# Small heads: four value products per unit placed as two pairs

### What is the reference?

```python
scores = jnp.einsum('bhqd,bhkd->bhqk', q, k) / jnp.sqrt(jnp.asarray(hd, x.dtype))
scores = jnp.where(causal, scores, jnp.asarray(-jnp.inf, x.dtype))
attn = jax.nn.softmax(scores, axis=-1)
y = jnp.einsum('bhqk,bhkd->bhqd', attn, v)
...
y = y + jnp.einsum('bhqk,xhkd->bhqd', ascores, av)
```

### What was edited?

Key tile 2's value products move from the first step of the next unit into its second, where those of tile 3 stand, and both go behind the adapter's transposes. Tile 0's move from the fourth step of a unit into its sixth, directly ahead of tile 1's.

```diff
                         if two == 0:
                             if u.has(2):
                                 turn_pair(u, 2, 0, 0)
-                            if u.has(-1):
-                                values(u, -1, 2)
                             if u.half() and u.has(-3):
                                 final(u)
                         if two == 1:
                             if u.has(2):
                                 turn_pair(u, 2, 0, 1)
-                            if u.has(-1):
-                                values(u, -1, 3)
                             if not u.half() and u.has(-2):
                                 adapter_turn(u)
+                            if u.has(-1):
+                                values(u, -1, 2)
+                                values(u, -1, 3)
                         if two == 2:
                             if u.has(1):
                                 shift_turn(u, 0)
...
                         if two == 3:
                             if u.has(2):
                                 turn_pair(u, 2, 1, 0)
-                            if u.has():
-                                values(u, 0, 0)
...
                         if two == 5:
                             if u.has(1):
                                 shift_turn(u, 1)
                             if u.has():
+                                values(u, 0, 0)
                                 values(u, 0, 1)
```

### Where does the old version spend its time?

How to read it: one execution, slowest core, us unless ns; L and a number is a source line. 1 busy time by engine, 2 the same in 40 slices (tenths; PEclk the granted TensorE clock), 3 DMA queues, 4 the chain that set the end, 5 groups by cost and what they waited for, 6 DMA issues and landing times. The chain is left out here.

```text
span 1732.3 us, 26681 instructions
## 1 busy us (share of the span) xinstructions
PE 1603.9 (93%) x8364; PEld 1248.4 (72%) x8364; DVE 1001.3 (58%) x2614; ACT 914.6 (53%) x1881; POOL 990.0 (57%) x1156
## 2 busy tenths in 40 slices
PE   6899999998979996889999999999999999979998
PEld 4587565656667874678878787877878788767886
DVE  6651656644583237465665666666675756666235
ACT  2212767661232222677777777777777777731231
POOL 2342646530313632688777788778787787812533
PEclk9899989998989998999999999999999999989999
DMA  2200000001076643445344443534445344454934
GB/s 88 104 1 3 2 1 2 2 2 38 1 271 220 226 151 115 91 104 122 86 110 111 107 115 79 124 94 109 121 100 131 73 104 91 92 184 161 344 126 152
DMA packets 311297, 179.99 MB, mean 104 GB/s; under 512 B 281608, under 2 KB 282968, under 8 KB 308769
## 3 DMA queue, kind: packets, MB, share of 16 engines
q1 hardware_dynamic: 299360, 152.54, 31.4%
q0 software_dynamic: 11840, 26.25, 4.8%
HBM read 111.08 MB, written 22.54 MB: 77 GB/s over the span
## 5 line engine op out<-in xcount | busy, mean ns | idle before, releaser
L1381 POOL TENSOR_TENSOR st_prob<-st_prob,st_rinv 128x512 f32<-128x512 f32 x256 | 273.7, 1069 | 167.4 <-DVE st_rinv L1463 167.4
L1385 POOL TENSOR_TENSOR st_plane<-st_prob,st_plane 128x512 f16<-128x512 f32 x256 | 311.1, 1226 | 0.2
L1470 DVE TENSOR_REDUCE st_nmax<-st_score 128x1 f32<-128x512 f32 x256 | 175.3, 685 | 198.1 <-PE st_score L114 197.6
L1316 ACT ACTIVATE st_prob<-st_score,st_nmax 128x512 f32<-128x512 f32 x256 | 175.3, 685 | 82.2 <-DVE st_nmax L1470 80.3
L1300 ACT ACTIVATE st_plane<-st_prob 128x512 f16<-128x512 f32 x256 | 160.3, 626 | 108.1 <-POOL st_prob L1381 107.9
L1426 DVE CAST st_ptlo<-st_plane_t 128x512 fp32r<-128x512 f16 x256 | 175.2, 685 | 2.4 <-DMA st_plane_t<-st_plane 2.4
L1295 ACT ACTIVATE st_pthi<-st_plane_t 128x512 fp32r<-128x512 f16 x256 | 159.7, 624 | 6.8 <-DMA st_plane_t<-st_plane 6.6
L2143 DVE CUSTOM_DVE_ANT_0 st1b_dump<-st1b_score,st1b_maskrow 128x128 f32<-128x128 f32 (+3 forms) x256 | 112.8, 488 | 82.2 <-PE st1b_score L1796 56.5
L791 POOL DMA_INDIRECT st_xg<-rows,st_source x62 | 62.8, 1013 | 108.3 <-DVE st_source L979 61.3
L1992 ACT ACTIVATE st1b_slabs<-st1b_across 128x512 f32<-128x512 f32 (+1 forms) x192 | 91.1, 531 | 61.0 <-PE st1b_across L1818 45.8
L661 PE MATMUL st_bank<-st_xts,st_raw 128*128 128x128 f32 x992 | 121.0, 275 | 0.7 <-issue 0.7
(11 more groups left out here) (395 smaller groups left out, 4001.4 us busy)
## 6 DMA issues: line engine op xcount, KB each, us to landing
st_raw<-in_moe_w SPq DMA_DIRECT2D x40, 768.0 KB, 17.8
sorted_outs<-st_ln_xn SPq DMA_DIRECT2D x62, 256.0 KB
st_qraw<-in_gqa_q SPq DMA_DIRECT2D x8, 1024.0 KB, 5.2
st_oraw<-in_gqa_o SPq DMA_DIRECT2D x8, 1024.0 KB, 5.2
rows<-st_ln_xn SPq DMA_DIRECT2D x2, 2048.0 KB, 14.7
st_kvraw<-in_gqa_kv SPq DMA_DIRECT2D x8, 512.0 KB, 3.9
st_plane_t<-st_plane SPq DMA_TRANSPOSE x256
st1a_raw<-in_w_attn SPq DMA_DIRECT2D x3, 1024.0 KB, 5.5
```

What stands on the lines that cost most here:

```text
L1316: act.activation(prob[:, t, :], score[t][:, :], ACT.Exp, bias=nmax[:, slot:slot + 1], accum_out=rsum[:, slot:slot + 1]).then_inc(exp_ready, 1)
L1381: pool.tensor_tensor(prob[:, t, :], prob[:, t, :], rinv[:, slot:slot + 1].broadcast_to([P, T]), ALU.mult).then_inc(norm_ready, 1)
L1385: pool.tensor_tensor(plane[t][:, T:2 * T], prob[:, t, :], plane[t][:, 0:T], ALU.subtract).then_inc(lower_ready, 1)
L1470: dve.tensor_reduce(nmax[:, slot:slot + 1], score[t][:, :], AX, ALU.max, negate=True).then_inc(nmax_ready, 1)
```

### How long did it take before?

| | us |
|---|---|
| median of 3 runs | 1726.2 |
| lowest, highest | 1723.43, 1727.36 |
| span of the profiled execution | 1732.3 |
| PE busy in the span | 1603.9 (93%) |
| PE busy from 287 to 314 us (27.00) | 26.15 |
| DVE, ACT, POOL busy in the same stretch | 17.20, 19.17, 15.45 |

### What was expected?

TensorE was taken to bound the small-head units; 0.3, 0.4 and 1.0 us lost against 0.3 and 0.4 saved made 0.9 to 1.0 us per two units, about 6.5 us in all: 1732 us, range 1724.5 to 1738.5.

### Faster or slower?

The edit cost 0.72% of the run time.

The changed kernel takes 1736.4 us (median of ten runs, 1731.04 to 1742.18) against 1723.48 us for the kernel before in the same comparison (ten runs, 1717.11 to 1727.67). The ratio is 1.0072 with a 95% interval of 1.0056 to 1.0087: slower by about 12.4 us. (The medians themselves lie 12.9 us apart.

A forecast was written before the change was run, and what follows sets the result against it.

The forecast's parts named there:

- Standing together saves 0.2 to 0.3 us a unit: Small-head units: joined value products save one switch in and out per pair, at most 0.3 us a unit, likelier 0.2.
- tile 2's group leaving the first step gains only part of its 0.57 us: Even unit: the second step's scores wait for VectorE's maximum, so only about 0.25 of 0.57 us is gained.
- tile 0's group leaving the fourth step lays bare ScalarE's copy: Even unit: the next transposes wait while ScalarE empties their one bank; 0.4 us is lost.
- In an odd unit the whole 1.0 us of tile 0's group is lost: Odd unit: VectorE's adapter work and maxima keep the sixth step's scores from ending earlier; 1.0 us lost.
- In exchange the odd unit gets back a wait of 0.29 us: Odd unit, third step: a 0.29 us wait goes, since two groups of value products stand before it.
- The sum, 0.9 to 1.0 us for two units and 6.5 us in all: Small-head stage: 0.3, 0.4 and 1.0 us lost, 0.3 and 0.4 saved per two units; about 6.5 us over eight pairs.
- The other side, engines that run ahead and give the waits back: VectorE and ScalarE start earlier, joined pairs save 0.15 us or more: about 1722 us; faster by over 0.2% given 0.10.

### Why the direction held and the size was only half

In this section the steps of a unit are counted from the first to the sixth. Units come in pairs: an even one, and an odd one that also holds 16 narrow adapter products in its third step. "Filler" is work of TensorE that stands where its next instruction would have to wait.

The kernel became 12.4 us slower (ratio 1.0072, interval 1.0056 to 1.0087). The main cause: the move of key tile 0's value products out of the fourth step takes away filler that stood where TensorE has to wait for VectorE and ScalarE. That costs twice, in waits at full clock and, by the runs the larger part, in TensorE's clock, which in the odd units falls to its lower level more often: in the 13 units between the start of the second and of the fifteenth it was low for 10.2 us before the change, for 23.9 us after it, and for 41.0 us with this move alone. With that move alone the kernel was 17.8 us slower than before; with the other move alone, tile 2's products placed beside tile 3's, it was 6.7 us faster. The clock's part is shown by filler: when the changed kernel computes tile 0's products once more in their old place in odd units, it does more work, its units at full clock keep their lengths of 12.69 and 15.17 us, and yet it is only 5.3 us slower than before instead of 12.4. The same filler in even units made it 20.9 us slower.

The forecast was 6.5 us slower, 1732 us with a range of 1724.5 to 1738.5. (Its base of 1726.2 us and 6.5 us make 1732.7, not the 1732.5 it gives; in the comparison the kernel before took 1723.48 us.) The direction and the waits that give it were foreseen. That 1736.4 us lies inside the range is in part luck, as two errors worked against each other: the net loss by waits was put too high and the clock wasn't priced.

Point by point:

- *Standing together saves 0.2 to 0.3 us a unit.* Right. The 512- and 384-column groups together take 1.64 us from start to start, apart 0.99 and 0.78 us; the other two 0.79 us instead of 0.57 and 0.36. That is 0.27 us a unit. (The durations that the forecast read, 1.06 and 0.64 us, leave 0.22 us that doesn't scale with the columns, a little over its 0.15 to 0.2 us; from start to start, 0.99 and 0.57 us, it is 0.15 us.) The forecast's sum used 0.2 us, 0.4 us for two units where 0.54 us was measured.
- *In an even unit, tile 2's group leaving the first step gains only part of its 0.57 us, since the next scores wait for VectorE's maximum, and tile 0's group leaving the fourth step lays bare ScalarE's copy.* Right in mechanism. The trace after names the maximum as what holds the second scores, and only 0.14 us of the 0.57 us was gained, not the 0.25 us forecast (the first two steps together grew by 0.29 us, where joining alone would have made them 0.14 us shorter). Without tile 0's group the transposes of the fifth step start 1.70 us (297.21 to 298.91) behind those of the fourth instead of 2.22 us (295.70 to 297.92 before the change), so 0.48 us of its 1.0 us was lost at ScalarE, first at its exponentials (0.21 us of idle time is named there) and then at the copy; 0.2 us came back in the sixth step. With each move alone the even unit grew by 0.29 us and by 0.10 us. The forecast of 0.5 us for both was 0.41 us.
- *In an odd unit the whole 1.0 us of tile 0's group is lost.* Right: with that move alone the odd unit grew by 0.86 us at full clock, which is 1.0 us less the 0.14 us that joining saves. As forecast, VectorE sets the time: from the scores of the fourth step to those of the sixth it is 3.95 us before the change and 3.94 us after it, with 1.0 us less of TensorE's work in between. Most of the wait shows one step sooner than the forecast had it, at the second scores of the fifth step, where VectorE's maximum is named.
- *In exchange the odd unit gets back a wait of 0.29 us.* Too small. With tile 2's move alone the odd unit shrank by 0.76 us. From the traces: 0.14 us by joining, 0.44 us at the shifted transposes of the third step (they start 1.20 us after that step's beginning before the change and 0.76 us after it), and about 0.2 us at the products that stood behind tile 2's group. The 0.29 us shown as idle was only the visible part of the wait: the row of the two score products ahead of it covers 0.62 us before the change and 0.28 us after it, so the second of them had started late as well. And the idle time didn't go altogether: 0.21 us for ScalarE's copy is still named there after the change.
- *The sum, 0.9 to 1.0 us for two units and 6.5 us in all.* This is the step that failed. At full clock two units lost 0.51 us, 3 to 4 us over the stage: the net loss was put nearly twice too high. What is lost, 1.7 us, was about right; what is saved was put too low, 0.3 and 0.4 us where the odd unit got back about 0.64 us beside the joining and joining saved 0.54 us. And the sum priced everything at full clock. The profiled stage became 12.2 us longer, 8.1 us of it between the start of the second and of the fifteenth unit. Six odd and six even units at full clock account for 3.1 us. The stretches at low clock, which grew from 10.2 to 23.9 us, account for the rest as near as it can be told: odd units that held one were 0.3 to 2.7 us longer than their undisturbed neighbours, 4.1 us in all before the change and 5.1 us after it, and the second unit, with such a stretch only after the change, grew by 4.0 us. Behind the fifteenth unit's start another 3.9 us were lost, with 6.8 us of low clock before and 13.7 us after. The low clock was already to be read before the change, where one odd unit at a mean clock of 0.81 took 17.75 us and its undisturbed neighbours 15.07 us. The forecast named no price for it. The two errors had opposite signs, and the larger was the missing clock.
- *The other side, engines that run ahead and give the waits back.* This happened for one of the two moves, tile 2's, and was outweighed by the other.

The Trainium skill, "TensorE: Matmul & The Clock Gate", section "HAM oscillation — how this bites in real kernels", describes this kind of loss, with pauses between groups of matmuls that make the clock go back and forth between its two levels. The traces agree that the clock goes back and forth, 1.00 in one odd unit and 0.81 in another. They differ in the pause: the page's main example has TensorE waiting for a DMA, and here TensorE is counted busy for 14.78 of 15.17 us of an undisturbed odd unit after the change, the longest idle time named there is 0.21 us, and yet the clock fell in five of seven odd units.

What stays open: why in the changed kernel some odd units keep the clock and others don't, why the filler in even units made all of them lose it, and whether the narrow adapter products ahead of the falls have a part in it, as they weren't changed in any run.

### What carries over to other kernels?

Work that doesn't depend on the waits around it is worth most where the engine would otherwise wait; before moving it to save a switch, list for each place what the next instruction waits for, and price the move by the difference. Where TensorE's clock already falls now and then at one place of the loop, work taken from that place can make it fall more often, as here, and the sum needs a second term for it. When the two halves of a change are independent, judge them singly: here one alone was faster (0.9961) and the other alone slower (1.0103).

### What did the runs show of the hardware?

In the 13 units between the start of the second and of the fifteenth, TensorE's granted clock fell to 1.2 GHz in stretches of 3.4 to 10.2 us, in units in which the engine was counted at least 97% busy (15.86 of 16.26 us, 17.45 of 17.75 us). It began to fall only in odd units, 7 to 11.3 us after their start, in all seven traces together. In the kernel with filler in even units it fell in each odd one from the second unit on, for 6.8 us, 9.1 to 9.8 us after the start. A stretch of 6.8 us made an odd unit 2.7 us longer in the kernels before (17.75 against 15.07 us) and changed (17.84 against 15.17 us), and 1.8 us in two units of the kernel with tile 0's move alone (17.71 and 17.73 against 15.93 us): less than half the stretch, 3.4 us. A likely reason, not shown by itself, is that part of it fell on waits for other engines. Eight matmuls (four value products of 512 columns, 1.0 us) placed 9.4 us into the changed kernel's odd units, where TensorE would have waited, left one such stretch of five in the profiled execution and added nothing at full clock.
